# Reordering the ends of both grouped attention loops of a two-layer decoder kernel

## The edit

The epilogue ("epi") gets a body of its own, `drain`. It projects head by head into the four score banks, between the last pairs, and those pairs run native. The first pair of each loop's first iteration is native too. In the prologue of the second loop the four context blocks of keys come ahead of the two blocks of new tokens, and the wait for the finished residual moves from block 0 to the fourth block. The context's high parts, and the second loop's first weight loads and splits, move into the first loop's last iteration. The last linear layer starts its first tile once two tiles are turned, and the gate products move behind its second tile. The bias load counts on another semaphore (`ld_wo0`), awaited only before the bias is added. The load of the next group's first query weights moves from step 6 to step 5 in every iteration.

```diff
-        def context_hi(act, t):
+        def context_hi(act, kind, t):
...
+            k = t - 12
+            if kind != "last" or k not in range(KC - 1):
+                return
...
-                    act.wait_ge(ld_f, 64)
...
+            if kind == "epi":
+                act.wait_ge(ld_f, 48)
+                for raw, hi, lo in last_weights:
+                    act.activation(hi[:], raw[:], ACT.Copy).then_inc(f_hi, 1)
...
-                cached_attention_added(eng)
-            if i == 2:
-
+                eng.wait_ge(shared.q_lo, REP * NKV)
+                eng.wait_ge(shared.x_acc, NT * (NKV - 1))
+            if i == 3:
+
+                if eng is nc.tensor:
+                    cached_attention_added(eng)
                 turn_tiles(eng, LN5, range(NT))
...
+        FIRST_BLOCKS = (0, 1, 3, 4, 2, 5)
+        FIRST_NEEDS = (2, 5, 5, 6)
...
+        def whole(kind, p):
+
+            return kind == "first" and p == 0 or kind == "epi"
...
+            def heads(G, t, hs):
+
+                return three(pe, PS[t], [(oTh[h][:, t * P:(t + 1) * P], oTl[h][:, t * P:(t + 1) * P],
+                                          WOh[h][:, :], WOl[h][:, :]) for h in hs],
+                             start=hs[0] == 0, stop=hs[-1] == REP - 1)
+
+            def drain(G):
+
+                item("epi", ("pv", 5, -1), G + 1)
+                pe.wait_ge(s.wo_split, REP * G + REP)
+                pe.wait_ge(s.o_lo, 8 * G + 4)
+                for t in range(NT):
+                    if t % 2 == 0:
+                        pe.wait_ge(s.exp_done, NQT * G + NQT - 1 + t // 2)
+                    heads(G, t, (0, 1))
+                item("epi", ("pv", 6, -1), G + 1)
+                pe.wait_ge(s.o_lo, 8 * G + 6)
+                for t in range(NT):
+                    heads(G, t, (2,))
+                item("epi", ("pv", 7, -1), G + 1)
+                for t in range(NT):
+                    if t % 2 == 0:
+                        pe.wait_ge(s.o_lo, 8 * G + 7 + t // 2)
+                    heads(G, t, (3,)).then_inc(s.wo_done, 1)
...
+            def drain(G):
+
+                turned(G, 11)
+                recip(G, NQT - 1)
+                for u in plan.late[NQT - 1]:
+                    item("last", u, G)
+                A.next_lo(v, 0)
+                turned(G, 12)
+                item("epi", ("pv", 5, -1), G + 1)
+                A.next_lo(v, 1)
+                turned(G, 13)
+                A.next_lo(v, 2)
+                turned(G, 14)
+                turned(G, 15)
+                item("epi", ("pv", 6, -1), G + 1)
+                item("epi", ("pv", 7, -1), G + 1)
+                for i in range(NT):
+                    v.wait_ge(s.wo_done, NT * G + i + 1)
+                    v.tensor_tensor(X[:, i, :], X[:, i, :], PS[i], ALU.add).then_inc(s.x_acc, 1)
+                    v.wait_ge(s.x_acc, NT * G + i + 1)
+                    norm_stats(v, A.next_norm, i)
+                    if i >= 1:
+                        normalise(v, A.next_norm, i - 1, xn_done)
+                    if i >= 2 and A.next_norm == LN6:
+                        turn_dve(v, LN6, i - 2)
+                normalise(v, A.next_norm, NT - 1, xn_done)
...
-                    if t == 6:
-                        if more:
-                            load_wq(sp, A, g + 1, 0)
-                        else:
-                            A.load_next(sp)
...
+                    if t == 4 and not more:
+                        A.load_next(sp)
+                    if t == 5 and follows:
+                        load_wq(sp, A if more else A5, g + 1, 0)
...
-            sp.dma_start(B1[:, :], a["b1"]).then_inc(ld_f, 16)
+            sp.dma_start(B1[:, :], a["b1"]).then_inc(ld_wo0, 16)
...
+            for t in range(2):
+                turn_pe(pe, LN6, t)
             pe.wait_ge(w1_s, 2)
+            pe.wait_ge(xt_lo, low(LN6, 0))
             linear(0)
+            for t in range(2, NT):
+                turn_pe(pe, LN6, t)
+            pe.wait_ge(xt_lo, low(LN6, 1))
+            linear(1)
+            pe.wait_ge(f_split, 1)
+            pe.wait_ge(xt_lo, low(LN6))
+
+            three(pe, PS[4][0:ER + E, :], [(ARh[:, k, :], ARl[:, k, :], XTh[:, k, :], XTl[:, k, :])
+                                           for k in range(KC)]).then_inc(g_done, 1)
+            linear(2)
             pe.wait_ge(g_ex, 1)
...
-            linear(1)
-            linear(2)
+            linear(3)
...
-            linear(3)
...
+            v.wait_ge(ld_wo0, 32)
             for t in range(NT):
                 v.tensor_tensor(X[:, t, :], X[:, t, :], B1[:, :], ALU.add).then_inc(xb, 1)
```

More of the change, by code:

```diff
@@ L540, in attention @@
             return A
-        def context_hi(act, t):
-            if t == 0:
+        def context_hi(act, kind, t):
+            k = t - 12
+            if kind != "last" or k not in range(KC - 1):
+                return
+            if k == 0:
                 act.wait_ge(ld_ctxT, 16)
@@ L548, in context_hi @@
                 act.wait_ge(A4.s.q_lo, REP * NKV)
-            if t < KC - 1:
-                act.activation(XCh[:, t, :].rearrange("p (b s) -> p b s", b=2)[:, :, 0:CTX],
-                               CTXraw[:, t, :, :], ACT.Copy).then_inc(ctx_hi, 1)
+                act.wait_ge(A4.s.lo_part, parts(A4, NKV - 1))
+            act.activation(XCh[:, k, :].rearrange("p (b s) -> p b s", b=2)[:, :, 0:CTX],
+                           CTXraw[:, k, :, :], ACT.Copy).then_inc(ctx_hi, 1)
         def context_lo(v, t):
@@ L576, in context_pool, with context_pool_hi, last_hi @@
                 .then_inc(ctx_pool, 1)
-        last_weights = ((ARraw, ARh, ARl), (BMraw, BMh, BMl))
-        def last_hi(act, t):
-            if t < 2:
-                if t == 0:
-                    act.wait_ge(ld_f, 64)
-                raw, hi, lo = last_weights[t]
-                act.activation(hi[:], raw[:], ACT.Copy).then_inc(f_hi, 1)
+        def context_pool_hi(pool, t):
+            if t == 12:
+                pool.wait_ge(ld_ctxT, 16)
+                pool.wait_ge(A4.s.v_copied, NKV)
+                pool.wait_ge(A4.s.q_lo, REP * NKV)
+                pool.wait_ge(A4.s.lo_part, parts(A4, NKV - 1))
+                pool.tensor_scalar(XCh[:, KC - 1, :].rearrange("p (b s) -> p b s", b=2)[:, :, 0:CTX],
+                                   CTXraw[:, KC - 1, :, :], 1.0, 1.0, ALU.mult, ALU.mult)\
+                    .then_inc(ctx_pool, 1)
+        last_weights = ((ARraw, ARh, ARl), (BMraw, BMh, BMl))
+        def last_hi(act, kind, t):
+            if kind == "epi":
+                act.wait_ge(ld_f, 48)
+                for raw, hi, lo in last_weights:
+                    act.activation(hi[:], raw[:], ACT.Copy).then_inc(f_hi, 1)
         def last_lo(v, t):
@@ L618, in build @@
                        12, 12, 4, (12, 1, 4, 8), (7, 9, 10, 10, 11, 12), XCh, XCl, cols5, wk5,
-                       (0, 1, 2, 3), 5 * NKV, 4)
+                       (0, 1, 2, 3), 5 * NKV - 2, 4)
         LN1, LNQ, LNF, LN4, LN5, LN6 = range(6)
@@ L666, in enter5 @@
                 eng.wait_ge(ctx_pool, 2)
-                cached_attention_added(eng)
-            if i == 2:
+                eng.wait_ge(shared.q_lo, REP * NKV)
[3 more added lines that the diff above has]
+                    cached_attention_added(eng)
                 turn_tiles(eng, LN5, range(NT))
-                if eng is nc.tensor:
-                    eng.wait_ge(xt_lo, low(LN5))
+            if i == 4 and eng is nc.tensor:
+                eng.wait_ge(xt_lo, low(LN5))
         A4.enter, A5.enter = enter4, enter5
         A4.wq1_steps, A5.wq1_steps = (10, 15), (9, 12)
+        A4.wo_steps, A5.wo_steps = (9, 10, 12, 13), (9, 10, 11, 13)
+        A4.last_pool, A5.last_pool = context_pool_hi, lambda pool, t: None
+        FIRST_BLOCKS = (0, 1, 3, 4, 2, 5)
+        FIRST_NEEDS = (2, 5, 5, 6)
+        A4.kv_block, A4.needs = lambda kind, i: i, lambda kind, i: A4.scaled[i]
+        A5.kv_block = lambda kind, i: FIRST_BLOCKS[i] if kind == "pro" else i
+        A5.needs = lambda kind, i: FIRST_NEEDS[i] if kind == "pro" else A5.scaled[i]
         A4.next_norm, A4.next_hi, A4.next_lo, A4.enter_pool = LN5, context_hi, context_lo, enter4_pool
@@ L779, in parts, with value_part @@
         def parts(A, G):
-            n = len(A.halves) + 1 if A.halves else 0
-            return A.halves_before + n * (G - A.g0)
+            return A.halves_before + (len(A.halves) + 1) * (G - A.g0)
+        def value_part(kind, A, g):
+            return parts(A, g) + (1 if kind == "first" else 0)
+        def whole(kind, p):
+            return kind == "first" and p == 0 or kind == "epi"
         def halved(kind, A, step, g, t):
@@ L787, in halved @@
                 s = 2 * p + LAG + 1
-                if s % NQT == t and present(kind, -(s // NQT)):
+                if s % NQT == t and present(kind, -(s // NQT)) and not whole(kind, p):
                     step(g - s // NQT, j, p)
@@ L864, in item @@
                     for j in range(plan.per):
```

(117 more changed lines are left out.)

20 lines of the change are left out of this document (1 added, 19 removed).

## The computation

```python
x = x + L0(x)                                  # attention, int8-like mixing, feed-forward
# L1 attn: 32 query heads, 8 key heads of 128; keys = 512 cached + 256 own
x = x + softmax(q @ k_full.T / sqrt(128)) @ v_full @ wo.T
# L1 xattn: kv = concat(context 512, own 256) per sequence, q and k RMS-normalised
x = x + softmax(rms(q) @ rms(kv @ Wk).T / sqrt(128)) @ (kv @ Wv) @ Wo
# L1 ffn
base = x_n @ W.T + b
gates = softmax(x_n @ Wr.T)
x = x + base + sum_e 2 * gates_e * (x_n @ A_e.T) @ Bm_e.T
```

## Baseline

| what | value |
|---|---|
| median of three runs | 1519.17 us |
| profiled execution, its own time | 1519.7 us |
| its span | 1517.9 us |
| PE busy | 1394.5 us, 92% |
| DVE busy | 1080.7 us, 71% |
| ACT busy | 700.0 us, 46% |
| POOL busy | 854.7 us, 56% |
| share of PE in the chain that ended last | 69% |

### One profiled run, no edit

The page is one execution under the profiler, slowest core; times in us unless marked ns, Lnnn a source line. Parts: engine busy times, 40 slices in busy tenths (PEclk is TensorE's granted clock), DMA queues, the critical chain, the costliest instruction groups (busy, mean ns, idle before and its releaser), DMA issues.

```text
span 1517.9 us, 26886 instructions
## 1 busy us (share of the span) xinstructions
PE 1394.5 (92%) x8097; PEld 1211.5 (80%) x8104; DVE 1080.7 (71%) x1930; ACT 700.0 (46%) x1393; POOL 854.7 (56%) x871
## 2 busy tenths in 40 slices
PE   6787799789999999999968899999999999999958
PEld 5555687678888888888857798989898989898846
DVE  6687776577877878788664677676767676767754
ACT  4884562444544545445323544443444453535411
POOL 3922353666766767666364575747475665757340
PEclk9999899999999999999989899999999999999979
DMA  4100351577767868777741566564747474746640
GB/s 159 50 1 15 140 179 49 190 232 234 263 217 258 260 214 274 223 247 253 260 143 42 184 199 191 165 220 141 247 129 245 152 228 152 231 142 215 210 130 28
DMA packets 200464, 269.88 MB, mean 178 GB/s; under 512 B 12594, under 2 KB 144050, under 8 KB 199890
## 3 DMA queue, kind: packets, MB, share of 16 engines
q1 hardware_dynamic: 200402, 269.12, 55.1%
HBM read 167.36 MB, written 101.71 MB: 177 GB/s over the span
## 4 chain that ended last, share of the span: by engine, by line
PE 69%; DVE 9%; issue 8%; ACT 5%; POOL 4%; DMA 4%; POOLq 0%; SPq 0%; ACTq 0%; another core or an unknown queue 0%; DVEq 0%
PE bank L756 18%; PE bank L757 17%; PE bank L758 17%; PE bank L892 8%; PE bank L1969 3%; DMA moved<-PR 2%; PE bank L1996 2%; ACT P L1651 1%; PE bank L858 1%; POOL PR L1244 1%; POOL WQh L1177 1%; DVE negm L1103 1%; PE bank L1878 1%; DMA WOraw<-in_wo 1%; DVE XN L694 1%
## 5 line engine op out<-in xcount | busy, mean ns | idle before, releaser
L1244 POOL TENSOR_SCALAR PR<-PR,lrec 128x768 f32<-128x768 f32 x256 | 242.0, 946 | 323.0 <-DVE lrec L1108 322.5
L1116 DVE STREAM_TRANSPOSE PT<-PD 128x768 f32<-128x768 f32 x256 | 248.1, 970 | 31.6 <-DMA PD<-moved 29.4
L984 ACT ACTIVATE PR<-bank,nmx,qsc 128x768 f32<-128x768 f32 x128 | 127.0, 992 | 237.9 <-DVE nmx L1100 213.9
L988 ACT ACTIVATE PR<-bank,negm 128x768 f32<-128x768 f32 x128 | 115.4, 902 | 208.5 <-DVE negm L1103 201.1
L892 PE MATMUL bank<-PT,V 128*128 128x256 f32 x768 | 178.5, 382 | 17.5 <-issue 17.5
L756 PE MATMUL bank<-KTh,qTh 128*128 128x512 f32 (+1 forms) x512 | 181.6, 355 | 12.5 <-ACT PR L988 4.5
L757 PE MATMUL bank<-KTl,qTh 128*128 128x512 f32 (+1 forms) x512 | 173.5, 339 | 0.0
L758 PE MATMUL bank<-KTh,qTl 128*128 128x512 f32 (+1 forms) x512 | 172.9, 338 | 0.0
L892 PEld LDWEIGHTS bank<-PT,V 128*128 128x128 f32 x768 | 142.7, 192 | 36.1 <-issue 18.7
L1103 DVE TENSOR_REDUCE negm<-bank 128x1 f32<-128x768 f32 x128 | 121.1, 946 | 25.8 <-PE bank L758 23.7
L756 PE MATMUL bank<-PTh,Vh 128*128 128x256 f32 x384 | 115.2, 300 | 20.4 <-issue 14.1
(11 more groups left out here) (267 smaller groups left out, 3694.8 us busy)
## 6 DMA issues: line engine op xcount, KB each, us to landing
moved<-PR SPq DMA_DIRECT2D x256, 384.0 KB, 3.0
PD<-moved SPq DMA_DIRECT2D x256, 384.0 KB, 3.6
WQraw<-in_wq SPq DMA_DIRECT2D x64, 256.0 KB, 3.8
WOraw<-in_wo SPq DMA_DIRECT2D x64, 256.0 KB, 4.3
WKVraw<-in_wkv SPq DMA_DIRECT2D x16, 512.0 KB, 5.0
GUraw<-in_gu SPq DMA_DIRECT2D x8, 896.0 KB, 5.2
WDraw<-in_wd SPq DMA_DIRECT2D x7, 512.0 KB, 3.5
C2raw<-in_ctx SPq DMA_DIRECT2D x1, 2048.0 KB, 10.6
```

Of the source, the lines that this page charges most:

```text
L984: act.activation(dst, src, ACT.Exp, bias=nmx[:, t % 4:t % 4 + 1], scale=qsc[:, h % 2, qt:qt + 1], accum_out=lsum[:, t % 4:t % 4 + 1]).then ...
L988: act.activation(dst, src, ACT.Exp, bias=negm[:, t % 4:t % 4 + 1], accum_out=lsum[:, t % 4:t % 4 + 1]).then_inc(s.exp_done, 1)
L1116: v.transpose(dst.rearrange("p k (c j) -> p c k j", c=4), PD[:, t % 4, :].rearrange("p (c k i) -> p c k i", c=4, i=32))\
L1244: pool.tensor_scalar(PR[:, t % 4, :], PR[:, t % 4, :], lrec[:, t % 4:t % 4 + 1], 1.0, ALU.mult, ALU.mult).then_inc(s.pn, 1)
```

## Timing with the edit

The edit saved 2.3% of the run time.

The changed kernel takes 1483.71 us (median of four runs, 1482.69 to 1485.06), beside 1518.88 us for the kernel before: a ratio of 0.9768, 95% interval 0.9751 to 0.9785, or 35 us less. The profiled execution took 1483.64 us, with a span of 1481.8 us.

The account below looks back on a forecast made before the run. TensorE was taken as nearly saturated inside the two loops, so gains were summed at the loop ends: 12 + 6 + 4 + 2 = 24 us less, giving 1495 us, between 1483 and 1508 us (faster 0.93).

Parts of the forecast that it names:

- At the end of the second loop, 12 us: Last epilogue: bias wait removed and projection by head, less a new bubble; of some 17 us, 12 counted as gain.
- The wait for the bias load: Second loop's end: ScalarE waits 8.36 us for the bias, VectorE's turns queue behind; TensorE is idle 14 us.
- projection by head: Second loop's end: three quarters of the projection fill the last pair's wait, leaving under 3 us behind it, not about 11.
- this bubble: Last layer: VectorE's normalisation sets the pace and the late gate chain opens a new bubble of perhaps 3 us.
- Between the loops, 6 and 4 us: Between the loops: projection by head saves about 6 us; four context key blocks running during new-token normalising save 4 us more.
- its rival, The way to the other side: Sixteen iterations: VectorE's drain order and the earlier query-weight load delay DMA-fed turns 2 us each, ending near 1527 us; slower 0.04.
- Native first pairs, 2 us: First pair of each loop: native spares the 2.55 us wait for the low part, less a slower product; 2 us together.

## Review

### Why the prediction was right, and which terms it mis-sized

The main cause of the 35 us is that TensorE stands idle less at the two loop ends and at the first pair of each loop: of the 36 us between the two profiled spans, 31 are idle time of TensorE. The largest single part is the bias load, which no longer holds up the last pairs. Put apart alone in the kernel before, it brought 12.2 us (1521.75 to 1509.58 us); put back into the changed kernel it cost 13 us (1496.68 beside 1483.71 us), of which the trace of the last stage leaves some 9.5 us to this wait. The two inner loops hardly moved: the second one, behind its first eight steps, gained 0.2 us of 590. The prediction said faster, 1495 us within 1483 to 1508 us, and 24 us less. The direction held, and the two loop ends and the first pairs are where the gain lies. But the time is 11 us lower than forecast, 0.7 us inside the range, and the fastest of the four runs (1482.69 us) lies outside it: terms of the sum were too small or missing, and that the range still holds is partly luck.

- **At the end of the second loop, 12 us: size near, split wrong.** The wait for the bias load was named as the cause of 14 us of idle TensorE, and 10.4 us were gained there. But by the prediction's figures projection by head was to spare about 8 us (11 us cut to under 3). The bias load apart, alone in the kernel before, gave 12.4 us in this stage, so the rest of the change costs 2 us net there. Against that kernel, the last pairs and the projection together are shorter, 21.5 us from the last exponential in place of 23.8, but from the projection's end to the last product it takes 29.6 us in place of 25.3. With the four heads behind the last pair again this second stretch took 25.6 us: the 4 us belong to projection by head. Only a quarter of the projection is left to cover VectorE's normalising, so the last layer's first product comes 5.0 us behind it, of which TensorE is busy 1.4 us, in place of 2.0 us with all four heads there, and it comes at the slower clock. The last twelve products wait 2.33 us for the gate chain (the softmax of the expert gates and what is scaled by it) and then run at the slower clock too (0.62 us long in the trace against 0.39 before). The prediction had this bubble at "perhaps 3 us". Part of it is the adding of the bias, 2.49 us on VectorE ahead of the chain's last subtraction, which stood ready some 0.9 us sooner (an estimate from the trace: ScalarE's part ended at 1471.81 us, VectorE's began at 1472.69 us, as the adding ended). The new order of the last layer was not tried by itself.
- **Between the loops, 6 and 4 us: both near, one term was missing.** With the projection put back behind the last pair this stage grew by 4.6 us; with the key blocks in their own order by 5.1 us (about 4 us each against the other variants of the changed kernel). The stage gained 11.6 us in all, so 2 to 3 us are left for the native last pairs and the earlier splits, which were not tried apart. The missing term lies ahead of it: the last seven steps of loop 1 shrank from 29.6 to 23.8 us. There the context and the next loop's weights had been loaded in one burst, on top of the tiles on their way through DRAM. With the context load alone back at its old step 2.5 of those 5.8 us were lost. The prediction had no such gain; of loads it spoke only in its rival, where one moved earlier costs time.
- **Native first pairs, 2 us: mis-sized.** With these pairs split again the first iteration of loop 1 grew by 2.6 us, and the first eight steps of loop 2 by 5.6 us (3 to 6 against the spread of the other kernels). The prediction took the idle 2.55 us and set a slower native product against it. But the split products behind the wait ran slowly too: in the kernel before, the stretch of the wait and the first pair of loop 2 takes 6.7 us with a granted clock of 0.50, in the changed one the native pair needs 2.6 us at 1.00. The two windows rows, of the kernel before and of the changed one:

```profile
850.50:857.20 6.70, 4.15 (x20) 4.08 (x20) 5.03 (x8) 2.77 (x5) 5.66 (x5) 0.50 0.18 64
```

```profile
829.00:831.60 2.60, 2.60 (x16) 2.32 (x14) 2.30 (x5) 1.08 (x2) 1.60 (x2) 1.00 0.44 165
```

- **The way to the other side** was a delay of 2 us in each of sixteen iterations, from VectorE's order of work and the query weights loaded one step earlier. It did not come: the inner iterations of both loops kept their lengths, except for 2.4 us more in the second iteration of loop 1 in this one profile, which none of the five variants of the changed kernel shows.

The five parts put back one at a time (the bias load, the projection behind the last pair, the split first pairs, the context load and the order of the key blocks) cost 13.0, 9.9, 6.5, 4.4 and 1.2 us against the changed kernel's 1483.71 us, together 35 us. That the sum meets the gain is partly luck: the last three have intervals that overlap the changed kernel's, and the kernel before itself had medians of 1518.88, 1518.15 and 1521.75 us beside these kernels, so a part of 1 to 4 us can't be read from whole times.

### What to carry to other kernels

Ask of a semaphore that counts several loads which of them the waiter needs: here a bias that is added near the very end held up the turns some 50 us earlier, and one separate count was worth a third of the whole gain. Price a wait of TensorE with the slower products behind it, not as idle time alone, and look for what else could be issued into it. And when a late product is moved forward, look at what it used to cover: the projection had hidden the normalising, and at the last loop end the change gained 2 us ahead of the projection's end and lost 4 us behind it.

### What the runs showed of the hardware

The lower of TensorE's two levels of clock came on top of the waits: with the bias load put back, a wait of 7.79 us was followed by a pair that took 5.46 us in place of 2.75. In the kernel before, the first pair of loop 2 came behind waits of 0.66 and 2.55 us and ran at a granted clock of 0.50, the level of 1.2 GHz; the score products between the two waits were at that level already. In the changed kernel the last epilogue, with the heads filling the waits, ran at 1.00, that is 2.4 GHz; with the heads moved behind the last pair, and waits of 2.76 and 3.71 us, the same stretch ran at 0.77. By the Trainium skill, page "TensorE: Matmul & The Clock Gate", section "What's actually happening", the throttled state is the default and activity releases it; these rows agree.

A small VectorE subtraction of 32 x 512 elements took 4.97 us in the changed kernel and 0.64 us with the bias apart alone. In the first it was issued while GpSimd subtracted 128 x 2048 elements, and the two end within 0.6 us of each other (timelines of VectorE and of GpSimd in the changed kernel):

```profile
1432.12 4.97 DVE L600 TENSOR_TENSOR BMl<-BMraw,BMh 32x512 fp32r<-32x512 f32 x1
1437.02 2.68 DVE L1168 STREAM_TRANSPOSE PT<-PD 128x768 f32<-128x768 f32 x3
```

```profile
1431.93 4.62 POOL L1667 TENSOR_TENSOR W1l<-W1raw,W1h 128x2048 fp32r<-128x2048 f32 x1
```

The same subtraction took 4.16 us in the kernel before, 3.86 us with the bias load put back and 1.93 us with the four heads behind the last pair: in each it started during GpSimd's and ended 0.5 to 0.6 us behind it. With the bias apart alone it was over before GpSimd's began (VectorE's timeline there, with a turn beside GpSimd's subtraction that ran from 1462.01 for 4.52 us):

```profile
1459.52 0.64 DVE L592 TENSOR_TENSOR BMl<-BMraw,BMh 32x512 fp32r<-32x512 f32 x1
...
1463.83 0.98 DVE L1116 STREAM_TRANSPOSE PT<-PD 128x768 f32<-128x768 f32 x1 [1.74 <-DMA PD<-moved]
```

The turn, with one operand, keeps its 0.98 us beside the same GpSimd work. The Trainium skill, page "SBUF — State Buffer", section "Who interferes with whom", says that a VectorE instruction with two SBUF inputs contends with a GpSimd instruction that reads SBUF, and that one with at most one SBUF input, outside the two-port modes, does not. These rows agree. In the changed kernel the second turn of pair 6 and both of pair 7 stand behind this subtraction in program order, and pair 6 waits 1.27 us.
